# Six expert-weight streams, gates applied on eviction, and real rows alone scattered to token order

## The edit

There are six streams of 32 tiles with six weight buffers, two of them in space that the dense layers leave. The normalized gates and the slot keys of each token are computed within the routing loop and written behind the token's row in `xn`, so that a gathered row (2336 bytes, before 2048) brings them along; from the eighth tile on, rows of padding are left out of the gather. Two small VectorE operations per tile find each slot's gate and a third its place, eight times the token number plus the rank. The evictions multiply by the gate. An indirect transfer of GpSimd writes only the real rows to that place, on the queue of the gathers and weights, in place of SyncE's write. The reading back is 32 plain transfers of 2 MB, 16 KB to a partition, and the combining only adds. TensorE's up multiplication of the next tile is parted around the transposes of the hidden rows.

```diff
-NSTR = 4
-XRING = 8
+NSTR = 6
+XRING = 7
+XW = 1168
-    xn = nc.dram_tensor("xn", [T, D], BF16).ap()
-    ys = nc.dram_tensor("ys", [NTILE * 128, D], F32).ap()
+    xn = nc.dram_tensor("xn", [T, XW // 2], F32).ap()
+    ys = nc.dram_tensor("ys", [T * TOPK, D], F32).ap()
...
 # TensorE
-            ex_up(0)
+            ex_up(0, 0, 8)
             for j in range(NTILE):
                 if j + 1 < NTILE:
-                    ex_up(j + 1)
+                    ex_up(j + 1, 0, 4)
                 ex_th(j)
+                if j + 1 < NTILE:
+                    ex_up(j + 1, 4, 8)
                 if j + 2 < NTILE:
                     ex_tx(j + 2)
                 ex_down(j)
...
 # ScalarE
-                act.copy(yv(j, 0, 512),
-                         fbank(2 + 2 * (j % 2))).then_inc(S.s_yA, 1)
+                act.activation(yv(j, 0, 512), fbank(2 + 2 * (j % 2)),
+                               AF.Copy, scale=gate[:, j:j + 1]
+                               ).then_inc(S.s_yA, 1)
...
 # VectorE
             for n in range(NT * TOPK):
+                if n == 48:
+                    gates()
...
+            def slot_gate(j):
+                s = tile_at(j)
+                dve.wait_ge(d_xi[j % XRING], 16 * (j // XRING + 1))
+                op = dve.scalar_tensor_tensor(
+                    sm(c0 + 64, 64), tile_row[:, 0:64], ex[:, s:s + 1],
+                    xs_cw(j), op0=ALU.is_equal, op1=ALU.mult,
+                    accum_out=gate[:, j:j + 1])
+                op.then_inc(S.s_gate, 1)
+                here(dve.scalar_tensor_tensor(
+                    sm(c0, 8), xs_k8(j), slotno[:, s:s + 1],
+                    tile_row[:, 0:8], op0=ALU.is_equal, op1=ALU.mult,
+                    accum_out=sm(c0 + 8)))
+                dve.tensor_tensor(dest[:, j:j + 1], sm(c0 + 8),
+                                  first[:, s:s + 1], op=ALU.add
+                                  ).then_inc(S.s_si, 1)
+                dve.wait_ge(S.s_si, j + 1)
+                dve.wait_ge(S.s_gate, j + 1)
...
-                dve.tensor_copy(yv(j, 512, 1024), fbank(3 + 2 * (j % 2))
-                                ).then_inc(S.s_yD, 1)
+                dve.tensor_scalar(yv(j, 512, 1024), fbank(3 + 2 * (j % 2)),
+                                  gate[:, j:j + 1], None, op0=ALU.mult
+                                  ).then_inc(S.s_yD, 1)
+                if j + 2 < NTILE:
+                    slot_gate(j + 2)
...
-                    op = dve.scalar_tensor_tensor(
-                        xt(t), gv(n), w8[:, n:n + 1], xt(t), op0=ALU.mult,
-                        op1=ALU.add)
+                    op = dve.tensor_tensor(xt(t), gv(n), xt(t), op=ALU.add)
...
 # GpSimd
+            def scatter(j):
+                gp.wait_ge(S.s_yA, j + 1)
+                gp.wait_ge(S.s_yD, j + 1)
+                gp.wait_ge(S.s_si, j + 1)
+                gp.indirect_dma_start(
+                    ys, bass.IndirectOffsetOnAxis(
+                        dest[:, j:j + 1].bitcast(U32), 0), yv(j), None,
+                    bounds_check=last_y, oob_is_err=False
+                ).then_inc(d_y[j % 4], 16)
...
             for j in range(NTILE):
                 if j + XRING < NTILE:
                     gp.wait_ge(S.s_tx, j + 1)
+                    gp.wait_ge(S.s_gate, j + 1)
+                    gp.wait_ge(S.s_si, j + 1)
                     gather(j + XRING)
+                scatter(j)
                 if j + NSTR < NTILE:
                     gp.wait_ge(S.s_y, j + 1)
                     fetch(j + NSTR)
...
-            for n in range(NT * TOPK):
-                if n >= 16:
-                    gp.wait_ge(S.s_cb, n - 15)
-                gp.indirect_dma_start(
-                    gv(n), None, ys, bass.IndirectOffsetOnAxis(
-                        slots[:, n:n + 1].bitcast(U32), 0)
-                ).then_inc(d_g[n % 16], 16)
+            ys_t = ys.rearrange("(t p k) n -> t p (k n)", p=128, k=TOPK)
+            for n in range(2 * NT):
+                if n >= 4:
+                    gp.wait_ge(S.s_cb, 4 * (n - 3))
+                o = (n % 4) * 4096
+                gp.dma_start(
+                    gbuf[:, o:o + 4096],
+                    ys_t[n // 2][:, (n % 2) * 4096:(n % 2 + 1) * 4096]
+                ).then_inc(d_g[n % 4], 16)
...
 # SyncE
-            for j in range(NTILE):
-                sp.wait_ge(S.s_yA, j + 1)
-                sp.wait_ge(S.s_yD, j + 1)
-                r0 = tile_at(j) * 128
-                sp.dma_start(ys[r0:r0 + 128, :], yv(j)
-                             ).then_inc(d_y[j % 4], 16)
```

More of the change, by code:

```diff
@@ L65 @@
     "s_te", "s_xn", "s_cw", "s_rk", "s_ohp", "s_oht", "s_inv", "s_idx",
-    "d_cv", "d_wb0", "d_wb1", "d_wb2", "d_wb3",
+    "d_cv", "d_cw", "s_gate", "s_si",
+    "d_wb0", "d_wb1", "d_wb2", "d_wb3", "d_wb4", "d_wb5",
     "d_y0", "d_y1", "d_y2", "d_y3",
@@ L69 @@
     "s_cb", "s_nm", "s_fsq", "s_fpre", "s_fstd", "s_fmur", "d_o0", "d_o1",
-] + ["d_g%d" % k for k in range(16)] + ["d_xi%d" % k for k in range(8)] + [
+] + ["d_g%d" % k for k in range(4)] + ["d_xi%d" % k for k in range(XRING)] + [
     "d_xz%d" % k for k in range(6)]
@@ L128, in build_program @@
         d_w2 = [S["d_w2_%d" % k] for k in range(4)]
-        d_wb = [S.d_wb0, S.d_wb1, S.d_wb2, S.d_wb3]
+        d_wb = [S["d_wb%d" % k] for k in range(NSTR)]
         d_y = [S.d_y0, S.d_y1, S.d_y2, S.d_y3]
         d_o = [S.d_o0, S.d_o1]
-        d_g = [S["d_g%d" % k] for k in range(16)]
+        d_g = [S["d_g%d" % k] for k in range(4)]
         d_xi = [S["d_xi%d" % k] for k in range(XRING)]
@@ L234, in lnix @@
             return (2 * i + which) * NT + t
-        wbuf = [slot(3, 0, 8192), slot(1, 0, 8192), slot(2, 0, 8192),
-                slot(0, 0, 8192)]
+        wbuf = [slot(3, 0, 8192), slot(1, 0, 8192), aT[:, 0:8192],
+                slot(2, 0, 8192), slot(0, 0, 8192), wk[:, 0:8192]]
         sig = slot(2, 0, 2048).bitcast(F32)
@@ L243, in build_program @@
         ge = slot(2, 4288, NTILE)[0:64, :]
-        ex = slot(2, 4480, 2 * NTILE).bitcast(F32)
-        same = slot(2, 4864, 2 * NTILE).bitcast(F32)
+        ex = wk[:, 20480:20864].bitcast(F32)
+        gate = wk[:, 20864:21248].bitcast(F32)
+        dest = wk[:, 21248:21632].bitcast(I32)
+        first = wk[:, 21632:22016].bitcast(F32)
+        slotno = wk[:, 18720:19104].bitcast(F32)
+        inv0 = smalls[:, 0:NTILE].bitcast(I32)
+        same = wk[:, 13312:13696].bitcast(F32)
         tpos_i = slot(2, 5248, 256).bitcast(I32)
@@ L256, in build_program @@
         k8 = wk[:, 23040:23296].bitcast(F32)
-        w8 = wk[:, 23296:23552].bitcast(F32)
         slots = wk[:, 23552:23808].bitcast(I32)
@@ L284, in oht, with xs_row, xs_cw, xs_k8 @@
             return wk[:, o:o + NTILE].bitcast(F16)
+        xs_at = [aT[:, 12288:12288 + XW], aT[:, 12288 + XW:12288 + 2 * XW],
+                 aT[:, 12288 + 2 * XW:12288 + 3 * XW],
+                 wk[:, 16384:16384 + XW], wk[:, 16384 + XW:16384 + 2 * XW],
+                 wk[:, 22016:22016 + XW], wk[:, 22016 + XW:22016 + 2 * XW]]
         def xs_in(j):
-            o = (j % XRING) * 1024
-            return aT[:, o:o + 1024]
+            return xs_at[j % XRING][:, 0:1024]
+        def xs_row(j):
+            return xs_at[j % XRING].bitcast(F32)
+        def xs_cw(j):
+            return xs_at[j % XRING][:, 1024:1152].bitcast(F32)
+        def xs_k8(j):
+            return xs_at[j % XRING][:, 1152:1168].bitcast(F32)
         def xs_T(j, lo=0, hi=1024):
@@ L762, in ex_tx, with ex_up @@
                 mm.then_inc(S.s_tx, 1)
[L764 to L768, removed]
+            def ex_up(j, lo, hi):
+                if lo == 0:
+                    te.wait_ge(d_wb[j % NSTR], 16 * (j // NSTR + 1))
+                    te.wait_ge(S.s_xe, j + 1)
+                    if j >= 2:
+                        te.wait_ge(S.s_hs, j - 1)
                 wb = wbuf[j % NSTR]
-                for dt in range(8):
+                for dt in range(lo, hi):
                     mm = te.matmul(fbank(j % 2),
@@ L774, in ex_up @@
                                    start=(dt == 0), stop=(dt == 7))
-                mm.then_inc(S.s_u, 1)
+                if hi == 8:
+                    mm.then_inc(S.s_u, 1)
             def ex_th(j):
@@ L963, in y_out @@
                 act.wait_ge(S.s_y, j + 1)
+                act.wait_ge(S.s_gate, j + 1)
                 if j >= 4:
@@ L1310, in vector_program, with gates @@
                         "p (d n) -> p d n", d=8)).then_inc(S.s_te, 1)
+            def gates():
+                dve.wait_ge(S.s_sg, 2)
+                here(dve.tensor_tensor(CW, mk, sig,
+                                       op=ALU.mult))
+                cw3 = CW.rearrange("p (t n) -> p t n", t=NT)
+                here(dve.reduce_sum(sm(c0 + 128, NT), cw3, axis=AX.X))
+                here(dve.tensor_scalar(sm(c0 + 144, NT), sm(c0 + 128, NT), 1e-8,
+                                       None, op0=ALU.add))
+                here(dve.reciprocal(sm(c0 + 160, NT), sm(c0 + 144, NT)))
```

(109 more changed lines are left out.)

## What the kernel has to compute

```python
shared = jax.nn.silu(xf @ Ws_up) @ Ws_down
aff = xf @ centroids.T                        # [T, 64]
_, idx = jax.lax.top_k(aff + expert_biases, 8)
w = jax.nn.sigmoid(jnp.take_along_axis(aff, idx, axis=1))
w = w / (jnp.sum(w, axis=-1, keepdims=True) + 1e-08)
cw = jnp.zeros((T, E)).at[jnp.arange(T)[:, None], idx].add(w)
h = jax.nn.silu(jnp.einsum('td,edf->etf', xf, W_up))     # 64 x 1024 x 512
y = jnp.einsum('etf,efd->etd', h, W_down)                # 64 x 512 x 1024
out = layernorm(xf + shared + jnp.einsum('etd,te->td', y, cw))
```

## Baseline

| what | value |
|---|---|
| time, median of 3 runs | 5025.77 us (lowest 5020.98) |
| the profiled execution, and its span | 5016.09 us, 5015.1 us |
| cores, shortest to longest | 4974.6 to 5015.1 us |
| PE, DVE, ACT, POOL busy | 82%, 44%, 30%, 16% of the span |
| software queue / hardware queue | 490.99 MB, 50.3% / 130.54 MB, 6.8% of 16 engines' span |
| the chain that ended last | PE 61%, DMA 13%, DVE 11%, issue 9%, ACT 4% |

### Its profile

The page is one execution under the profiler, slowest core; times in us unless marked ns, Lnnn a source line. Parts: engine busy times, 40 slices in busy tenths (PEclk is TensorE's granted clock), DMA queues, the critical chain, the costliest instruction groups (busy, mean ns, idle before and its releaser), DMA issues.

```text
span 5015.1 us, 68906 instructions; the slowest of 8 cores (4974.6 to 5015.1 us)
## 1 busy us (share of the span) xinstructions
PE 4124.6 (82%) x22548; PEld 1950.5 (39%) x22548; DVE 2225.4 (44%) x4199; ACT 1489.0 (30%) x3166; POOL 816.7 (16%) x895
## 2 busy tenths in 40 slices
PE   2998999899999989899989989996777777778700
PEld 1444444344444444444434444442333333334300
DVE  2564333666333556533345643444533333323267
ACT  3444122545311344421144432223111111112111
POOL 0000000000000000000000000002733333333275
PEclk9999999999999999999999999997999999999955
DMA  6666453372745166455317465601387876787798
GB/s 138 83 86 85 68 85 50 51 101 38 115 68 75 27 88 98 66 79 75 51 34 109 61 111 81 119 11 58 118 260 230 269 235 220 243 241 225 234 310 297
DMA packets 271554, 625.94 MB, mean 125 GB/s; under 512 B 35952, under 2 KB 135280, under 8 KB 262896
## 3 DMA queue, kind: packets, MB, share of 16 engines
q0 software_dynamic: 231472, 490.99, 50.3%
q1 hardware_dynamic: 39744, 130.54, 6.8%
HBM read 1011.62 MB, written 247.46 MB: 251 GB/s over the span
## 4 chain that ended last, share of the span: by engine, by line
PE 61%; DMA 13%; DVE 11%; issue 9%; ACT 4%; POOL 1%; DVEq 0%; SPq 0%; ACTq 0%; POOLq 0%
PE Pf L613 18%; PE Pf L640 17%; DMA wS<-wexp,wk 10%; PE Pf L360 5%; PE Pf L795 5%; PE Pf L771 5%; PE Pf L550 4%; PE Pf L368 3%; ACT wk L893 2%; DMA wS<-ys,wk 2%; POOL wS L1640 1%; DVE x_sb L1240 1%; DVE aT L1085 1%; ACT wk L873 1%; DVE smalls L1137 1%
## 5 line engine op out<-in xcount | busy, mean ns | idle before, releaser
L1240 DVE TENSOR_TENSOR x_sb<-Pf,x_sb 128x1024 f32<-128x1024 f32 x512 | 626.3, 1224 | 1090.8 <-PE Pf L640 1002.8
L640 PE MATMUL Pf<-wS,wk 128*128 128x512 bf16 x4224 | 959.3, 385 | 3.7 <-DVE x_sb L1240 3.0
L613 PE MATMUL Pf<-aT,wS 128*128 128x512 bf16 x4224 | 934.2, 384 | 21.7 <-ACT wk L955 16.7
L955 ACT ACTIVATE wk<-Pf,smalls 128x512 bf16<-128x512 f32 x512 | 351.3, 687 | 1311.2 <-PE Pf L613 1311.2
L613 PEld LDWEIGHTS Pf<-aT,wS 128*128 128x128 bf16 x4224 | 414.8, 99 | 528.8 <-issue 42.0
L640 PEld LDWEIGHTS Pf<-wS,wk 128*128 128x128 bf16 x4224 | 405.8, 98 | 507.6 <-issue 129.6
L771 PE MATMUL Pf<-wS,aT 128*128 128x512 bf16 x1536 | 413.1, 418 | 178.3 <-DMA wS<-wexp,wk 173.2
L368 PE MATMUL Pf<-wS,aT 128*128 128x512 bf16 x2048 | 490.5, 384 | 3.3 <-ACT wk L911 1.7
L795 PE MATMUL Pf<-wS,aT 128*128 128x512 bf16 x1536 | 366.1, 381 | 97.0 <-DVE aT L1442 82.7
L1524 POOL DMA_INDIRECT wS<-wexp,wk x192 | 190.0, 989 | 765.4 <-PE Pf L795 698.9
L771 PEld LDWEIGHTS Pf<-wS,aT 128*128 128x128 bf16 x1536 | 155.7, 104 | 401.7 <-issue 256.4
(11 more groups left out here) (192 smaller groups left out, 4337.5 us busy)
## 6 DMA issues: line engine op xcount, KB each, us to landing
ys<-wk SPq DMA_DIRECT2D x192, 512.0 KB
wexp<-Wup POOLq DMA_DIRECT2D x64, 1024.0 KB, 13.3
wexp<-Wdn POOLq DMA_DIRECT2D x64, 1024.0 KB, 18.1
wS<-W POOLq DMA_DIRECT2D x64, 1024.0 KB, 14.7
x_sb<-x SPq DMA_DIRECT2D x4, 2048.0 KB, 42.8
wS<-Wk POOLq DMA_DIRECT2D x4, 2048.0 KB, 14.3
wS<-Wq POOLq DMA_DIRECT2D x4, 2048.0 KB, 14.6
wS<-Wv POOLq DMA_DIRECT2D x4, 2048.0 KB, 14.0
```

What stands on the lines that cost most here:

```text
L613: mm = te.matmul(fbank(bank), slot(k, dt * 512 + fs * 128, 128), aTv(dt, tc * 512, (tc + 1) * 512), start=(dt == 0), stop=(dt == 7))
L640: mm = te.matmul(fbank(pair + half), hidv(fs, t * 128, (t + 1) * 128), slot(k, 4096 + fs * 1024 + half * 512, 512), start=(fs == 0), stop= ...
L955: op = act.activation(dst, fbank(j % 2), AF.Gelu, bias=sm(BH + g * 4 + fs), scale=1.0)
L1240: op = dve.tensor_tensor(xt(t), fpair(pair), xt(t), op=ALU.add)
```

## A guess before measuring

The prediction took TensorE to set the pace of the expert tiles, with transfers near their own limit and limiting the end. It took 75, 113 and 15 us off 5026 us, giving 4823 us, range 4755 to 4925 us.

## On the chip

The edit saved 3.0% of the run time.

The changed kernel takes 4865.35 us (median of 4 runs, 4858.0 to 4912.15) against 5025.7 us: the ratio is 0.9704, with a 95% interval of 0.9626 to 0.9781. The eight cores no longer agree. This view lists the span and the mean granted clock of each core in the profiled execution of the changed kernel; before, the cores lay between 4974.6 and 5015.1 us.

A forecast was written before the change was run, and what follows sets the result against it.

The forecast's parts named there:

- The reading back: End of the kernel: transfers 0.98 busy at 320 GB/s, bytes unchanged, so longer runs bring little, a gain of 15 us.
- the lead: Expert tiles: each weight fetch gets about five tiles of head start in place of three, shortening TensorE's waits for weights.
- The term for the weights: Expert tiles: TensorE's 173 us of waits for expert weights shrink to 60 us, a gain of 113 us.
- Fetches still come in clumps, so I keep 60 of 173 us: Expert tiles: weight fetches remain bunched, so 60 of TensorE's 173 us of waits for weights stay.
- The reason given beside the lead, less traffic: Expert tiles: without padding, writes fall from 101 to 67 MB and gathers from 50 to 38, helping cut weight waits.
- The term for the copy: Expert tiles: TensorE's 81 us of waits for VectorE's copy of transposed hidden rows go nearly whole, a gain of 75 us.
- The way to the slower side: Expert tiles: result rows stuck behind weight fetches add 266 us, to about 5090 us; slower by over 2%, chance 0.04.

## Afterwards

### Why the prediction was right in sum and wrong in its terms

The prediction was 4823 us, in a range of 4755 to 4925; 4865 us was measured. It took 75 us off for the copy of the hidden rows, 113 for the weights and 15 for the reading back, 203 in all; the slowest core gave 160. Two errors of opposite sign stand behind that, so that the sum came out is in part luck: on the half of the chip that ran as planned the cores took 4716 to 4741 us, below the range, and only a delay on the other half, which no term had, brought the slowest core back into it.

**The main cause of the speed-up is the six weight streams.** With the number of streams alone put back to four, the changed kernel took 5000 to 5010 us, where the kernel before took 5010 to 5029 on that chip, and TensorE waited 173.2 us for weights, as before; on cores that were not delayed the expert tiles took 1101 to 1126 us in place of 890 to 905. The lengths say why. A fetch is issued when the tile that last used its buffer is done, and needed when TensorE starts the up multiplication one tile ahead: the lead is two tiles with four streams, four with six. (The prediction said three and five.) Four tiles of 4.63 us (890 us / 192) are 18.5 us, two are 9.3, and GpSimd issues the fetch only some 3 us after the tile's last multiplication (4103.98 and 4107.06 us for one tile of the changed kernel), behind the scatter of its rows. That leaves about 6 us with two tiles and 15 with four. The fetches that held TensorE up fit this: with four streams nearly all of those on the chain of one core took 8.6 to 17.5 us from issue, with six the shortest on the chains of four cores took 15.1. That it is the lead, and not another effect of six buffers, is worked out from these lengths; no run shortened the lead with six buffers in place.

**The term for the weights was too small.** The step that failed is "Fetches still come in clumps, so I keep 60 of 173 us": 11.3 us were left on a core that was not late. Also its price was more than its waits: where TensorE waited for weights, its granted clock fell, 0.93 over the stretch before, 0.92 with four streams and 1.00 after. Before, it fell to half (1.2 GHz) 37 times on that core, each time at a wait for weights, for 153.5 us in all, which I estimate at half of that, 77 us, of lost time; after the change it fell once. The expert tiles went from 1183 to 890 us there, 293 us: all of TensorE's waits in them fell from 283 to 61 us, 222 less, and the clock accounts for about the rest. The clock's price hangs on the waits for weights, not on those for the copy: with the up multiplication put back in one piece the copy's waits returned (101.8 us, none over 1.4 us), and the clock stayed at 1.00.

**The reason given beside the lead, less traffic, was not the cause.** With four streams the traffic was already as small as it is now and the waits stayed; with six streams and all padded rows written again by SyncE, they were 17 to 41 us. Traffic or the second queue costs something, some 42 us on cores that were not delayed (4768 against 4726 us in the mean), mostly not as waits for weights.

**The term for the copy was right as a wait**: 92.4 us became 7.6. Its worth is less than that. With the up multiplication in one piece 101.8 us of that wait came back and the tiles took 931 to 944 us instead of 890 to 905, so 75 us was about 30 too many. In the slowest core's time it shows as nothing: 4851 and 4887 us without the parting, 4858 to 4912 with it.

**The reading back** gave 8.6 us on core 7 and 27 on core 3, the slowest, for 15 predicted. On core 7 the transfers stayed the limit, fully busy at 339 GB/s in place of 327, on the same bytes; why the half with core 3 gained more was not tried.

**The way to the slower side did not come.** Result rows on the weights' queue were to be held back by fetches until their four buffers ran out. On the cores that were not late no engine shows a wait for a written row in the expert tiles, with 80% of the engines' time taken by that one queue.

**What no term had is lateness on half of the chip.** On four of the eight cores VectorE and ScalarE see TensorE's results up to 4.8 us after their recorded end, in the expert tiles (the stages ahead of them end at the same time on all cores). It cost the slowest core 120 to 140 us (4857.0 us against 4717.2 to 4736.8 on the other half): its expert tiles took 1048 us, those of a core on the other half 890. It is not the scatter (it stays with SyncE's writes), nor the burst of transposes (it stays when they are spread), and not data traffic alone (60 idle waits per tile on SyncE raised the expert tiles of that half from 906 to 1141 us to 1143 to 1351 and left the other half where it was). That half, in every run of the changed kernel and its variants, is the one whose trace loses an eighth to a quarter of its semaphore records. But loss and lateness do not go together core by core: of two cores of that half that kept 17,956 and 17,588 updates, one had 16 late tiles of 192 (VectorE's copy over 0.7 us behind the recorded end of the transposes; 912 us of expert tiles) and the other 78 (1048 us). The recording of the trace, and the delivery of instructions, are the causes that these runs leave; neither was shown, and whether a run without recording has the delay stays open. Before the change two cores showed it too (65 and 76 late tiles), and their expert tiles took no longer than those of others, 1166 and 1183 us (the rest 1152 to 1189), which would fit if it passed in the time that TensorE waited for weights; that was not tried.

NOTIFIC — the notification-queue block, a page of the Trainium skill, says in its section 7.1 that the block's internal pipeline holds its producers back rather than lose a record inside the block; no run here shows that block, and our traces did lose records, so it stands only as a way in which recording could delay an engine.

### What to carry to other kernels

Count the lead of a ring of buffers from the instruction that frees one to the instruction that needs the next, in tiles of the pace you hope for and not of the present one, take off what lies between the freeing and the issue, and compare it with the transfers that were waited for: here 2 x 4.63 us less 3, against 8.6 us and more. A long wait of TensorE can cost clock as well (those for weights, up to 6 us, went with 0.93 in place of 1.00), so removing it gives more than its length; waits of at most 1.4 us did not, and two waits at one place give less than their sum. Read all cores before the slowest one: a kernel with less slack may bring out a delay that cost little before.

### What the runs showed of the hardware that was not expected

- Cores with the same program and data of the same shape differ by up to 230 us in one run (4722.4 and 4951.9, both on the half that lost records), at granted clocks of 0.954 and 0.942; the late half was cores 4 to 7 in four kernels on one chip, cores 0 to 3 in two on another.
- 11,500 instructions that only look at a semaphore, on an idle engine, cost the cores of the late half 224 to 293 us and showed nothing on the other (4717.3 to 4742.2 us beside 4723.8 to 4741.2), one profiled run of each.
- In the expert tiles before the change, TensorE's granted clock on core 7 fell to 1.2 GHz 37 times, each time at a wait for weights (58 waits of up to 5.4 us); with the up multiplication in one piece it stayed at 2.4 GHz on core 3 through 191 waits of at most 1.5 us, 102 us in all.
- In the changed kernel one software queue keeps the transfer engines busy for 79.7% of the time at 271 GB/s, gathers, weights and scattered rows together, without a wait for a written row on the half that was not late.
